# VectorE runs its background steps one scan later than the other engines

**Profiler page.** The page is one execution under the profiler, slowest core; times in us unless marked ns, Lnnn a source line. Parts: engine busy times, 40 slices in busy tenths (PEclk is TensorE's granted clock), DMA queues, the critical chain, the costliest instruction groups (busy, mean ns, idle before and its releaser), DMA issues.

```text
span 4839.1 us, 51451 instructions; the slowest of 8 cores (4817.2 to 4839.1 us)
## 1 busy us (share of the span) xinstructions
PE 2914.4 (60%) x11792; PEld 1061.5 (22%) x11792; DVE 3541.4 (73%) x3108; ACT 2535.4 (52%) x3844; POOL 2194.7 (45%) x1062
## 2 busy tenths in 40 slices
PE   2447265473365474665574755766757667667779
PEld 0113021121021121221231212322313223222334
DVE  1122588988888888989789888888889888888111
ACT  3154467766667667665545565545445354453322
POOL 0000355555545455556456555555556555555000
PEclk8768587695587596786796967987979879889889
DMA  9834544345435343235243332342543423323454
GB/s 141 145 109 128 166 135 128 116 149 143 130 124 181 121 154 106 81 95 181 72 136 133 114 117 81 116 150 70 166 134 103 150 74 120 133 79 102 152 174 144
DMA packets 228201, 611.29 MB, mean 126 GB/s; under 512 B 22688, under 2 KB 105088, under 8 KB 217024
## 3 DMA queue, kind: packets, MB, share of 16 engines
q1 hardware_dynamic: 223104, 579.39, 38.0%
q0 software_dynamic: 4800, 28.61, 4.5%
HBM read 510.44 MB, written 140.77 MB: 135 GB/s over the span
## 4 chain that ended last, share of the span: by engine, by line
issue 29%; DVE 28%; PE 20%; ACT 10%; DMA 6%; POOL 3%; DVEq 2%; SPq 1%; another core or an unknown queue 1%; ACTq 0%; POOLq 0%
DVE r_h L1028 15%; DVE r_bt L995 8%; PE ps_w L1210 5%; POOL r_tmp L1292 3%; PE ps_w L1196 3%; PE ps_w L1170 3%; PE ps_w L1110 2%; PE ps_y L1238 2%; PE ps_w L1104 2%; DMA r_w<-wout_bf 2%; DMA r_w<-wmod 1%; ACT b_s L633 1%; ACT ps_dA L750 1%; ACT b_s L658 1%
## 5 line engine op out<-in xcount | busy, mean ns | idle before, releaser
L1292 POOL TENSOR_TENSOR r_tmp<-r_h,b_C 128x1024 bf16<-128x1024 f32 x1024 | 2175.9, 2125 | 2199.6 <-DVE r_bt L995 2196.1
L1028 DVE TENSOR_TENSOR_SCAN r_h<-ps_dA,st_h,r_bt 128x1024 f32<-128x1024 f32 x1024 | 2402.8, 2347 | 7.6 <-ACT st_h L764 7.4
L750 ACT ACTIVATE ps_dA<-r_g,c_A 128x1024 f32<-128x1024 bf16 x1024 | 1145.7, 1119 | 1474.4 <-DVE r_h L1028 1462.5
L1238 PE MATMUL ps_y<-r_tmp,c_eye 128*128 128x512 bf16 x2048 | 779.9, 471 | 1390.4 <-POOL r_tmp L1292 1199.9
L995 DVE TENSOR_TENSOR r_bt<-r_g,b_B 128x1024 bf16<-128x1024 bf16 x1024 | 702.2, 686 | 13.5 <-DMA b_B<-bc_hbm 13.3
L1238 PEld LDWEIGHTS ps_y<-r_tmp,c_eye 128*128 128x128 bf16 x2048 | 152.3, 101 | 1908.9 <-issue 1880.4
L1196 PE MATMUL ps_w<-b_t,r_w 128*128 128x512 bf16 x2048 | 488.6, 391 | 33.6 <-ACT b_t L704 33.6
L1210 PE MATMUL ps_w<-b_u,r_w 128*128 128x512 bf16 x2048 | 491.6, 393 | 0.0
L1104 PE MATMUL ps_w<-b_u,r_w 128*128 128x512 bf16 x1024 | 263.5, 404 | 133.9 <-DVE b_s L876 79.8
L876 DVE SCALAR_TENSOR_TENSOR b_s<-b_s,ps_w 128x512 bf16<-128x512 f32 x128 | 87.1, 680 | 298.0 <-ACT b_s L633 236.7
L1196 PEld LDWEIGHTS ps_w<-b_t,r_w 128*128 128x128 bf16 x2048 | 204.6, 100 | 293.9 <-issue 66.6
(11 more groups left out here) (123 smaller groups left out, 2549.9 us busy)
## 6 DMA issues: line engine op xcount, KB each, us to landing
r_w<-win_bf SPq DMA_DIRECT2D x128, 640.0 KB, 4.9
r_w<-w2q_bf SPq DMA_DIRECT2D x144, 512.0 KB, 4.0
r_g<-g_hbm SPq DMA_DIRECT2D x64, 1024.0 KB, 6.3
r_w<-w1q_bf SPq DMA_DIRECT2D x128, 512.0 KB, 3.5
g_hbm<-b_u SPq DMA_DIRECT2D x128, 256.0 KB, 2.4
r_w<-wout_bf SPq DMA_DIRECT2D x64, 512.0 KB, 4.1
b_u<-xs SPq DMA_DIRECT2D x32, 512.0 KB, 8.8
g_hbm<-b_s SPq DMA_DIRECT2D x128, 128.0 KB, 4.0
```

The source lines that it names most:

```text
L750: act.activation(ps_dA[u % 2][:], r_g[j % 2][:, 0:SS], AF.Exp, scale=c_A[:, g * NS + n:g * NS + n + 1]).then_inc(s_dA, 1)
L1028: dve.tensor_tensor_scan(r_h[u % 3][:], ps_dA[u % 2][:], r_bt[u % 3][:], st_h[:, col:col + 1], op0=OP.mult, op1=OP.add).then_inc(s_scan, 1)
L1238: mm = pe.matmul(ps_y[:, hh * 512:(hh + 1) * 512], c_eye[:], r_tmp[v % 4][:, hh * 512:(hh + 1) * 512], start=(n == 0), stop=False)
L1292: pool.tensor_tensor(r_tmp[v % 4][:], r_h[v % 3][:], b_C16[:, n * SS:(n + 1) * SS], OP.mult).then_inc(s_tmp, 1)
```

**Starting point.**

- profiled execution: 4840.6 us, span 4839.1 us
- VectorE busy: 3541.4 us (73%)
- TensorE busy: 2914.4 us (60%)
- ScalarE busy: 2535.4 us (52%)
- GpSimd busy: 2194.7 us (45%)
- scan, L1028, VectorE: x1024, 2347 ns each
- injection, L995, VectorE: x1024, 686 ns each
- decay, L750, ScalarE: x1024, 1119 ns each
- state multiply, L1292, GpSimd: x1024, 2125 ns each
- of the 1024 scans, those between 550 and 4340 us: 983

**Task.**

```python
h = _layernorm(x) * (1 + ca) + sa
proj = _layernorm(h, ln_gamma, ln_beta) @ W_in + b_in      # 1024 -> 2 x 2048
u, res = jnp.split(proj, 2, axis=-1)
u = silu(causal_conv4(u) + conv_b)
dt, Bm, Cm = split(u @ W_x)
delta = softplus(dt @ W_dt + b_dt)
# selective scan, for 2048 channels d and 16 states n:
#   h[d,n] = exp(delta[d] * A[d,n]) * h[d,n] + delta[d] * u[d] * B[n];  y[d] = sum_n h[d,n] * C[n]
y = (y + u * D) * silu(res)
x = x + ga * (y @ W_out + b_out + h)
h = _layernorm(x) * (1 + cb) + sb
x = x + gb * quantized_ffn(h)                              # 1024 -> 4096 -> 1024
```

**Patch.** In VectorE's loop the background steps of unit u - 1 are run in unit u, so after scan u - 1 has been issued and not before it. The other engines and the DMA queue keep their places. One small clamp in the preparation of the feed-forward weights (L1010) moves a unit later as well. Within VectorE's steps nothing changes, and every semaphore wait stays.

```diff
         inject(0)
         for u in range(NU + 8):
             j, n = divmod(u, NS)
-            if u < NU:
-                for p, i in BESIDE[u]:
+
+            if 1 <= u <= NU:
+                for p, i in BESIDE[u - 1]:
                     bg(p, i)
             k, r = divmod(u, PIECE_UNITS)
-            if k < len(PIECES) and r == 3:
+            if k < len(PIECES) and r == 4:
                 dve.wait_ge(s_pa, k + 1)
                 dve.tensor_scalar(pr_f, pr_f, MAGIC - 128.0, MAGIC + 127.0, op0=OP.max, op1=OP.min
                                   ).then_inc(s_pv, 1)
```

**Effect.** The edit saved 8.5% of the run time.

The kernel after takes 4458.0 us (median, 4436.1 to 4508.6) against 4878.5 us for the kernel before in the same comparison: ratio 0.9148, 95% interval 0.9091 to 0.9205, or 8.5% less. The forecast was 4570 us.

What follows compares the result with a forecast made beforehand. The prediction took VectorE to set the pace while scans run. Of 535 us idle, 50, 75 and 120 were subtracted, leaving 290 us saved: 4860 - 290 = 4570 us, range 4440 to 4745.

Steps and rivals of the forecast that it cites:

- VectorE sets the pace: In the scan part: VectorE is the limiting engine, busy 1771.5 of 2050 us, with about 535 us idle over roughly 3950 us.
- The idle time lies before background steps: VectorE's waits for ScalarE or TensorE results of the same unit, mostly 1 to 3 us each; most should vanish.
- 50 us kept where ScalarE is nearly full: Six phases of the delta pipeline, ScalarE busy 44.64 of 50 us: about 50 us of VectorE's idle time stays.
- 75 us kept where TensorE starts heavy work at a lowered clock: About twelve beginnings of TensorE-heavy steps, VectorE idle 12 of 50 us: half of that idle time, 75 us, stays.
- 120 us of new waits by the longer way back: TensorE gets PSUM banks, ScalarE its inputs from VectorE, a unit later: scans and late background chains wait about 120 us more.
- The way to the other side: Some 300 pair and LayerNorm steps each cost 2 us more than saved: about 4960 us; slower by over 2% given 0.07.

Runs made afterwards that it cites:

- run 37: Not a label: 37 counts clamps in that run, the kernel before with VectorE's injection put ahead of its background steps; 4852.1 us, ratio 0.9989.

**Why the prediction was right in direction and too small in size.**

The main cause, outright: in the kernel before, VectorE stood idle 566 of 3960 us of the scan part, and 392 us of that (69%) in units with two background steps, which are 318 of 1024. There the second step asks for an operand that ScalarE or TensorE makes in that same unit; on ScalarE it stands behind a decay of 1.12 us that itself can begin only when the scan has ended. Run one scan later, that step mostly finds its operand ready, and the idle time of the two-step intervals fell to 75 us. With only those second steps late (318 of 1342 steps) the kernel took 4558.8 us, ratio 0.939, 71% of the gain; with only the steps of one-step units late (706 steps, which also piles three steps into 318 units) it took 4804.2 us, ratio 0.989. The whole change gives 0.915. No run put ScalarE's background steps ahead of its decay, so how much of the wait is due to the decay's place and how much to the step's being in the same unit is not separated.

Point by point:

- VectorE sets the pace, with about 535 us idle in the scan part: right; it was 566 us, and afterwards 175 us on a core with 3559 us of scan part. Busy time stayed (3394 and 3384 us).
- The idle time lies before background steps, which wait for a result made in the same unit, and most of it vanishes with a unit of slack: right for the larger part. Intervals with two steps shrank from 4.79 to 3.78 us, those with one only from 3.46 to 3.34 us. In these the step's producer mostly stands a unit earlier already; they held 174 us of idle time, and 101 us remain.
- 50 us kept where ScalarE is nearly full (busy 44.64 of 50 us), in the steps that make delta: somewhat too much. The intervals with those steps held 70 us of idle time before and hold 34 us after.
- 75 us kept where TensorE starts heavy work at a lowered clock: too much. VectorE's readers of TensorE's banks (L949, L972) wait 34 us after, together.
- 120 us of new waits by the longer way back (scans that wait for decays, and late background chains): this is the step that failed, by its size. Scans wait 33 us (29.9 on the head of ScalarE's unit, 2.7 on GpSimd), where they waited 7, so some 26 us are new. The mechanism is real: with every step two scans late in place of one, the scans wait 356 us for ScalarE, and the ratio is 0.987. By the order of ScalarE's program, one scan of lag hides it because ScalarE has the decay of the next unit out before it comes to the background steps in which it may stand; no run changed how far ahead the decays are issued.
- The way to the other side, with the way back dominating at about 4960 us: it did not happen at one scan of lag. Its price was also mis-added: 300 steps that each cost 2 us more than the lag saves would be 600 us more, not 100. With two scans of lag the way back took most of the gain (4784.2 us), and mostly in the projection pairs, where it was placed (4.90 us from scan to scan, 3.74 at one scan of lag).

The sum: forecast as left idle were 50 + 75 + 120 = 245 us, measured 175 us; forecast as idle before were 535 us, measured 566 us. Both errors point the same way: 391 us of idle time went where 290 were forecast. Some 79 of the 175 us that stayed stand in waits that no term names: 39 us before a step of the projection pairs that reads ScalarE's tanh (L876), 125 before, and 40 us before the clamp of the weight preparation. Without these the idle time left would have been overstated by still more, and the measured 4458.0 us lies only 18 us above the range's lower end of 4440 us, so that the range held owes something to luck. The medians differ by 420 us and the two profiled cores by 388 us; the rest is that the median of before lies 39 us above its profiled core and that of after 7 us above its own. The move of the weight preparation's clamp, which the prediction's sum left out, gave ratio 0.9965 (0.9934 to 0.9996) alone, some 17 us.

**What to carry to other kernels.**

When several engines walk one schedule in step, look at the iterations that hold two dependent steps: the consumer there waits for a producer that stands behind its own per-iteration work. A lag of one iteration for the consuming engine took most of these waits away here and cost 26 us of new waits of the scans. How long a lag pays seems to be set by what the other engines issue ahead of their own waits: here decays are issued one unit ahead, one unit of lag brought 8.5%, and two units kept 1.4%; other distances were not tried. Before moving VectorE's work, see what GpSimd runs beside it: with VectorE's injection put ahead of its background steps, 131 us less idle time were paid back as 131 us more busy time, and the kernel took 4852.1 us, ratio 0.999.

**What the runs showed of the hardware that was not expected.**

With VectorE's injection put ahead of its background steps, GpSimd's multiply overlaps those steps, which it mostly did not before. A 16-bit clamp of 128x512 on VectorE then took 441 ns on average, 276 ns before; the fp32 clamp of 128x1024 went from 743 to 1451 ns, while the operation that reads one operand from PSUM (L876) stayed (678 and 683 ns). The length of a slowed clamp is set by the end of the multiply. In that run 37 of the 16-bit clamps started with over 0.4 us of a multiply still to run, and all of them ended 0.15 us after it; 34 of the fp32 clamps did, and all ended 0.55 us after it. So they look held until the multiply is over, and not slowed in proportion. The Trainium skill, page "SBUF — State Buffer", section "SBUF: two separate sides", calls the port pair that the two engines share "an exclusive lock, not a bandwidth split"; the held clamps and the unmoved PSUM reader agree with it.

The scan with its decay in PSUM shows no such effect. In the kernel with a lag of two scans, 957 scans ran beside a multiply and took 2339 ns on average, and 67 ran without one and took 2349 ns.
